# A DLRM tower on one core: fifteen fields looked up by one-hot products, low parts on VectorE, and a rearranged last stage

## The chip, the cores and the metric

The kernel runs on one core of a Trainium2 chip. The metric is the device time in microseconds (us) of one execution; the median of three runs is compared. Five engines work beside each other: TensorE (PE in the profile; PEld are its weight loads), VectorE (DVE), ScalarE (ACT), GpSimd (POOL) and SyncE (SP), which here only issues transfers. Each runs its own list of instructions in order and waits on semaphores.

## The reference

For each of 2048 samples the reference looks up one row of 64 numbers in each of 32 embedding tables, forms all products between pairs of the 32 rows, appends 16 dense numbers, and runs three dense layers:

```python
e = jnp.stack([tbl_f[ids[:, f]] for f in range(32)], axis=1)      # 2048 x 32 x 64
gram = jnp.einsum('bnd,bmd->bnm', e, e)
z = gram[:, rows, cols]                                           # 496 pairs, upper triangle
h = jnp.concatenate([z, dense_ctx], axis=1)                       # 512
h = jnp.maximum(h @ W_top1 + b_top1, 0.0)                         # 512
h = jnp.maximum(h @ W_top2 + b_top2, 0.0)                         # 256
y = h @ W_top3
```

Nine tables have 1000 rows, eight have 1250, thirteen have 12500 and two have 125000.

## The kernel before

The batch is cut into eight super tiles of 256 samples. A field's rows come in one of two ways.

**Gathered.** The large tables' fields are fetched by GpSimd with indirect DMAs of 128 rows each (line 316), two for a field and a super tile.

**Looked up.** The 16 smallest tables are kept on the chip, 125 partitions by 8 or 10 rows a partition (`SPAN`). VectorE compares the ids with row numbers and writes a one-hot tile for each of the 8 or 10 (line 628); TensorE multiplies the one-hot tiles with the table (line 383), two halves by 8 or 10 products, that is 16 or 20 products a unit. A unit is a field that is looked up. So that bf16 products give fp32 values, a table is split into three bf16 parts: ScalarE makes the high part (line 553), VectorE subtracts it (`take_high`, line 659), ScalarE makes the middle part (line 557), and a last subtraction leaves the low part (`low`). The low parts of even units are subtracted by GpSimd between its gathers (lines 301 to 304, placed by `LOW_BEHIND`), those of odd units by VectorE (line 662). The remainder of a table stands in one of three buffers (`residue`) until its low part is done. ScalarE copies each unit's result from PSUM (`keep_parts`, line 519).

**Head.** The first super tile's 16 units are looked up while the tables are split. On VectorE the order for unit u is: one-hot tiles of u+2, `take_high` of u+2, `low` of u+1. On ScalarE `middle(u)` stands ahead of `high(u+2)` and `keep_parts(u-1)`. TensorE runs a few products that nothing reads ahead of each unit (`stay_warm`).

**Steps.** A step s transposes the rows of super tile s in eight groups of four fields (`transpose_group`), which are drained to `emb_t`, and then forms the products of pairs (`gram_batch`, four batches in the first four of eight slots). Between groups and slots the units of super tile s+1 are looked up, as `TURN_UNITS` and `GRAM_UNITS` say, and in slots 4 to 7 the three layers of super tile s-1 are computed. ScalarE and VectorE fold each batch of products into `folded` (lines 512 and 613); then SyncE moves the folded products into `pairs` by 16 transfers (`MOVES`) and places the dense numbers by four more. VectorE keeps three one-hot tiles ahead of TensorE in a ring of four.

**Pace of the gathers.** Each gather waits for a mark: a point of TensorE's work (`pe_marks`, `mark_at`), half a super tile ahead of need (`LEAD`). The first half of a super tile's gathers thus has marks in the step two before, the second half in the step before.

**End.** Step 7 looks nothing up. Its transposes use four PSUM banks, drained by ScalarE (even groups) and VectorE (odd groups). Ahead of the last group 32 products keep TensorE busy. After its pair products come the layers of super tile 6, and then those of 7; ten of the last 16 moves are issued by SyncE and six by GpSimd, SyncE waits for all of them, issues the four dense placements, and layer 1 of super tile 7 waits for these.

## Time and profile before

| what | value |
|---|---|
| three runs | 507.99, 503.85, 507.16 us, median 507.16 |
| the profiled execution | 503.56 us; span from first to last instruction 501.7 us |
| busy | PE 418.7 us (83%), DVE 289.0 (58%), POOL 272.9 (54%), ACT 158.5 (32%) |
| lookup products (line 383) | 2272, on the ending chain for 36.9% of the span |
| granted TensorE clock, mean | 0.962 of full speed |

Busy time is an average over stages with different limits, so the stages are read apart: the head (up to 70 us), step 0 (to 136 us), steps 1 to 6 and the end (from 459 us). "Idle before, with the releaser" is time in which an engine had nothing under way, and what ended it; "issue" there means that the profile shows nothing it waited for. The ends of products are modelled.

### The profile page before, as it was taken

The numbers are of one execution on the slowest core, as the hardware profiler recorded it, in microseconds if no ns is written. First come the engines' busy times: TensorE is split into PE (matmuls) and PEld (weight loads), VectorE is DVE, ScalarE is ACT, GpSimd is POOL, SyncE is SP. The second block draws the span as 40 slices with busy tenths as digits, with TensorE's granted clock in tenths as the row PEclk, the third lists the DMA queues.
The fourth block names the chain that finished last, engine by engine and source line by source line (L and its number), as shares of the span: only waits on it lengthen the run. The fifth ranks groups of instructions, "written<-read, shape, count | busy, mean of one in ns | idle before, by whom it ended". The sixth has DMA issues, their size and how long they took to land.

```text
span 501.7 us, 13077 instructions
## 1 busy us (share of the span) xinstructions
PE 418.7 (83%) x5388; PEld 369.3 (74%) x5388; DVE 289.0 (58%) x1205; ACT 158.5 (32%) x311; POOL 272.9 (54%) x274
## 2 busy tenths in 40 slices
PE   4878664876897899789888989789988989899887
PEld 3766563765797788778786869778877878798865
DVE  4999962664667545775276617764486527732200
ACT  5545601321243213322342224322342233333122
POOL 6888876655546465656555556655665556400010
PEclk9987986988899999999999999999999999999999
DMA  4547131000122023101220123002210111001010
GB/s 105 148 142 216 26 98 22 22 23 22 38 67 77 21 61 93 35 21 45 78 66 21 27 59 103 20 21 60 77 52 20 39 43 24 20 21 26 3 43 2
DMA packets 21402, 26.43 MB, mean 53 GB/s; under 512 B 9825, under 2 KB 14145, under 8 KB 20465
## 3 DMA queue, kind: packets, MB, share of 16 engines
q1 hardware_dynamic: 12816, 16.93, 10.1%
q0 software_dynamic: 8384, 8.60, 8.8%
q8 instruction: 43, 0.70, 0.6%
q14 instruction: 15, 0.12, 0.1%
q10 hardware_dynamic: 144, 0.07, 0.0%
HBM read 21.30 MB, written 0.07 MB: 43 GB/s over the span
## 4 chain that ended last, share of the span: by engine, by line
PE 72%; issue 11%; POOL 10%; ACT 2%; SPq 1%; DMA 1%; another core or an unknown queue 1%; DVE 0%; POOLq 0%; DVEq 0%
PE turn_ps L383 37%; PE gram_ps L400 11%; PE mlp_ps L412 11%; POOL rows L316 8%; PE mlp_ps L354 5%; PE mlp_ps L422 4%; PE mlp_ps L357 2%; POOL split_sb L303 2%; SPq L213 1%; ACT parts L519 1%; PE gram_ps L436 1%; ACT h L507 0%; SPq L279 0%; PE mlp_ps L429 0%
## 5 line engine op out<-in xcount | busy, mean ns | idle before, releaser
L316 POOL DMA_INDIRECT rows<-tbl,index x256 | 259.6, 1014 | 165.7 <-issue 46.9
L628 DVE TENSOR_SCALAR onehot<-place,codes_sb 125x256 bf16<-125x256 f16 x1136 | 245.1, 304 | 50.0 <-PE turn_ps L383 43.4
L383 PE MATMUL turn_ps<-split_sb,onehot 125*128 125x192 bf16 x2272 | 220.2, 254 | 31.5 <-issue 18.2
L383 PEld LDWEIGHTS turn_ps<-split_sb,onehot 125*128 125x128 bf16 x2272 | 195.1, 101 | 42.6 <-issue 21.7
L519 ACT CAST parts<-turn_ps 128x384 bf16<-128x384 f32 x128 | 61.3, 480 | 170.3 <-PE turn_ps L383 151.7
L400 PE MATMUL gram_ps<-emb_t 64*64 64x64 f32 x2048 | 58.9, 229 | 25.7 <-issue 24.7
L400 PEld LDWEIGHTS gram_ps<-emb_t 64*64 64x64 f32 x2048 | 45.9, 137 | 39.6 <-issue 37.8
L613 DVE COPY_PREDICATED folded<-second_sb,gram_ps 128x512 f32<-128x512 int32 x32 | 23.2, 725 | 64.1 <-issue 32.6
L412 PE MATMUL mlp_ps<-pairs,w_sb 128*128 128x256 f32 x256 | 56.9, 380 | 1.0 <-DMA pairs<-dense 1.0
L606 DVE COPY y_room<-mlp_ps 1x256 f32<-1x256 f32 x8 | 5.0, 625 | 86.0 <-PE mlp_ps L429 86.0
L412 PEld LDWEIGHTS mlp_ps<-pairs,w_sb 128*128 128x128 f32 x256 | 48.0, 190 | 7.7 <-DMA pairs<-dense 1.5
L496 ACT COPY emb_t<-mlp_ps 128x512 f32<-128x512 f32 x58 | 34.3, 591 | 24.9 <-PE mlp_ps L354 14.5
L512 ACT COPY folded<-gram_ps 128x512 f32<-128x512 f32 x32 | 18.7, 585 | 62.6 <-PE gram_ps L400 62.6
L354 PE MATMUL mlp_ps<-ident_bf,parts 128*128 128x128 bf16 x360 | 26.5, 224 | 9.7 <-ACT parts L519 7.0
L354 PEld LDWEIGHTS mlp_ps<-ident_bf,parts 128*128 128x128 bf16 x360 | 22.6, 101 | 15.0 <-ACT parts L519 8.0
L422 PE MATMUL mlp_ps<-h,w_sb 128*128 128x256 f32 x128 | 30.3, 383 | 3.4 <-ACT h L507 3.4
L422 PEld LDWEIGHTS mlp_ps<-h,w_sb 128*128 128x128 f32 x128 | 23.7, 189 | 8.7 <-ACT h L507 5.4
L507 ACT ACTIVATE h<-mlp_ps,b_sb 128x256 f32<-128x256 f32 x32 | 13.4, 470 | 52.3 <-PE mlp_ps L412 40.3
L213 POOL DMA_DIRECT2D pairs<-folded x6 | 3.0, 520 | 39.8 <-DVE folded L613 39.8
L357 PE MATMUL mlp_ps<-ident_sb,rows 128*128 128x128 f32 x120 | 18.1, 272 | 0.8 <-issue 0.8
L368 PE MATMUL gram_ps<-head_half,picks_sb 32*125 32x256 f16 x32 | 7.6, 385 | 7.4 <-DVE head_half L668 3.9
L357 PEld LDWEIGHTS mlp_ps<-ident_sb,rows 128*128 128x128 f32 x120 | 13.3, 141 | 0.4 <-issue 0.4
(39 smaller groups left out, 124.5 us busy)
## 6 DMA issues: line engine op xcount, KB each, us to landing
place<-ids_scratch SPq DMA_DIRECT2D x6, 1000.0 KB
rows<-tbl,index POOLq DMA_INDIRECT x256
pairs<-folded SPq DMA_DIRECT2D x122, 32.0 KB
emb_t<-tbl SPq DMA_DIRECT2D x8, 250.0 KB
folded<-tbl SPq DMA_DIRECT2D x5, 312.5 KB
w_sb<-w SPq DMA_DIRECT2D x1, 1024.0 KB
y_room<-tbl SPq DMA_DIRECT2D x2, 312.5 KB
w_sb<-w SPq DMA_DIRECT2D x1, 512.0 KB
```

What stands on the lines that cost most here:

```text
L316: nc.gpsimd.indirect_dma_start(rows[:, s % 2, slot - UNITS, t, :], None, tables[f][:, :], bass.IndirectOffsetOnAxis(index[:, s, t, f:f + 1 ...
L354: last = nc.tensor.matmul(turn_bank[g % banks][:, k, :], parts[:, slot, a].rearrange("p t d -> p (t d)"), ident_bf[:], start=(a == 0), sto ...
L357: last = nc.tensor.transpose(turn_bank[g % banks][:, k, :], rows[:, parity, slot - UNITS].rearrange("p t d -> p (t d)"), ident_sb[:])
L383: last = nc.tensor.matmul(turn_ps[:, n % 2].rearrange("p k b -> p (k b)")[:, t * PARTS * DIM:(t + 1) * PARTS * DIM], onehot[:, n % RING, c ...
L400: last = nc.tensor.matmul(gram_ps[FIELDS * i:FIELDS * (i + SIDE), k % 2, t, u].rearrange("p h ij -> p (h ij)"), e.rearrange("p b f -> p (b ...
L412: last = nc.tensor.matmul(mlp_ps[:, o // 2, o % 2, :], w1_sb[:, jj, P * o:P * (o + 1)], pairs[:, parity, :, jj, :], start=(jj == 0), stop= ...
L422: last = nc.tensor.matmul(mlp_ps[:, 0, o, :], w2_sb[:, k, P * o:P * (o + 1)], h1[:, k, :], start=(k == 0), stop=(k == OT1 - 1))
L496: copy(emb_t[:, :, GROUP_F * g:GROUP_F * (g + 1)], turn_bank[g % banks].rearrange("p f b -> p b f")).then_inc(done, 1)
L512: nc.scalar.copy(folded[:, parity, :, :, BATCH_Q * k:BATCH_Q * (k + 1)].rearrange("p i j (q t) -> p (i j) q t", t=TILES), gram_ps[:, k % 2 ...
L519: nc.scalar.copy(parts[:, u], turn_ps[:, n % 2].rearrange("p k b -> p (k b)")[:, 0:TILES * PARTS * DIM] .rearrange("p (t a d) -> p a t d", ...
L613: nc.vector.copy_predicated(folded[:, parity, :, :, BATCH_Q * k:BATCH_Q * (k + 1)].rearrange("p i j (q t) -> p (i j) q t", t=TILES), secon ...
L628: last = nc.vector.tensor_scalar(onehot[:, n % RING, c, :], place[:, parity, u, :], codes_sb[:, CODE_AT[SPAN[u]] + c:CODE_AT[SPAN[u]] + c ...
```

## The change

The sixteenth unit (a table of 1250 rows) is no longer looked up but gathered, in all eight super tiles. All low parts are made by VectorE; the remainders use two buffers, not three. In slots 2 to 4 of a step one unit stands where slot 2 had two. In step 7 the transposes alternate between two banks (the lookup's), layer 1 of super tile 6 runs ahead of the last group of transposes, layer 2 of super tile 6 follows the pair products, and its layer 3 comes with 12 idle products before and after. The last 16 moves are split over SyncE (6), ScalarE (5) and GpSimd (5). The dense numbers of super tile 7 are loaded early into a tile of their own, and VectorE writes them into `pairs` by one predicated copy after the moves, in place of four transfers.

```diff
-WARM_FIRST, WARM_NEXT, WARM_LAST = 12, 4, 32
+WARM_FIRST, WARM_NEXT, WARM_LAST = 12, 4, 12
-LOOKED_UP = sorted(range(FIELDS), key=lambda f: (VOCAB[f], f))[:16]
+LOOKED_UP = sorted(range(FIELDS), key=lambda f: (VOCAB[f], f))[:15]
-PIECES = [(0, 4), (4, 8), (8, 12), (12, 16)]
+PIECES = [(0, 4), (4, 8), (8, 12), (12, 15)]
-GRAM_UNITS = [[7, 8], [9, 10], [11, 12], [13], [14], [], [], [15]]
+GRAM_UNITS = [[7, 8], [9, 10], [11], [12], [13], [], [], [14]]
-LOW_BEHIND = [6 + 4 * n for n in range((UNITS + 1) // 2)]
-SP_MOVES = 10
+SP_MOVES, ACT_MOVES = 6, 5
...
-        residue = [h1[0:TP].rearrange("p o b -> p (o b)"), pairs[0:TP, 0].rearrange("p i j q -> p (i j q)"),
-                   pairs[0:TP, 1].rearrange("p i j q -> p (i j q)")]
+        residue = [h1[0:TP].rearrange("p o b -> p (o b)"), pairs[0:TP, 0].rearrange("p i j q -> p (i j q)")]
+        last_bank = [turn_ps[:, 0], turn_ps[:, 1]]
-                     for h in range(2)] + [turn_ps[:, 0], turn_ps[:, 1]]
+                     for h in range(2)]
...
@@ SyncE, behind the load of second_sb and ahead of the weights @@
+            sp.dma_start(dense_mask[:], dense_cells).then_inc(last_dense_loaded, 16)
+            sp.wait_ge(last_dense_cleared, 1)
+            for jj in range(CHUNKS):
+                sp.dma_start(last_dense[HALF + jj:P:FIELDS + CHUNKS],
+                             dense[SUPERS - 1].rearrange("(a b) (i q) -> b a i q", b=CHUNKS, i=QUAD)[jj]
+                             ).then_inc(last_dense_loaded, 16)
...
@@ SyncE, rearrange_pairs @@
-                sp.wait_ge(pairs_moved, 16 * (len(MOVES) * s + own))
-                if own < len(MOVES):
-                    sp.wait_ge(moved_by_pool, 16 * (len(MOVES) - own))
+                if not place_dense:
+                    return
+                sp.wait_ge(pairs_moved, 16 * len(MOVES) * (s + 1))
-            rearrange_pairs(SUPERS - 1, 1, own=SP_MOVES)
+            rearrange_pairs(SUPERS - 1, 1, own=SP_MOVES, place_dense=False)
...
@@ GpSimd @@
-            def low(u):
-                pool.wait_ge(middle_split, u + 1)
-                nc.gpsimd.tensor_tensor(part(u, 2), table_rows(u, residue[u % len(residue)]), part(u, 1),
-                                        ALU.subtract).then_inc(table_split[0], 1)
-                        if made in LOW_BEHIND:
-                            low(2 * LOW_BEHIND.index(made))
-            for i, jq in MOVES[SP_MOVES:]:
+            for i, jq in MOVES[SP_MOVES + ACT_MOVES:]:
...
@@ TensorE, transpose_group: one wait per bank of two in step 7 as well @@
-                        pe.wait_ge(turned_by_dve, (g - 1) // 2 - 1)
+                        pe.wait_ge(turned_by_dve, (g - 1) // 2)
-                        pe.wait_ge(turned_drained, EMPTY + GROUPS * s + g // 2 - 1)
+                        pe.wait_ge(turned_drained, EMPTY + GROUPS * s + g // 2)
...
@@ TensorE, step @@
                     if not ahead and g == GROUPS - 1:
+                        for o in range(OT1):
+                            layer1_tile(s - 1, o, 1 - parity, turn - 1 + parity)
                         pe.wait_ge(second_copied, GRAM_EMPTY + GRAM_BATCHES * s)
                         stay_warm(WARM_LAST, last_warm)
...
@@ TensorE, after step 7 @@
-            for s in (SUPERS - 2, SUPERS - 1):
-                for o in range(OT1):
-                    layer1_tile(s, o, s % 2, s // 2)
-                layer2(s)
-                layer3(s)
+            layer2(SUPERS - 2)
+            pe.wait_ge(second_copied, GRAM_EMPTY + GRAM_BATCHES * SUPERS)
+            stay_warm(WARM_LAST, last_warm)
+            layer3(SUPERS - 2)
+            stay_warm(WARM_LAST, last_warm)
+            for o in range(OT1):
+                layer1_tile(SUPERS - 1, o, 1, None)
+            layer2(SUPERS - 1)
+            layer3(SUPERS - 1)
...
@@ ScalarE, in step 7 behind the drains, and after step 7 @@
+                if not ahead:
+                    layer1_half(s - 1, 0)
+                    layer1_half(s - 1, 1)
-            for s in (SUPERS - 2, SUPERS - 1):
-                layer1_half(s, 0)
-                layer1_half(s, 1)
-                layer2_drain(s)
+            act.wait_ge(second_copied, GRAM_EMPTY + GRAM_BATCHES * SUPERS)
+            for i, jq in MOVES[SP_MOVES:SP_MOVES + ACT_MOVES]:
+                move_cells(act, i, jq, 1).then_inc(moved_by_act, 16)
+            layer2_drain(SUPERS - 2)
+            layer1_half(SUPERS - 1, 0)
+            layer1_half(SUPERS - 1, 1)
+            layer2_drain(SUPERS - 1)
...
@@ VectorE, head @@
+            nc.vector.memset(last_dense[:], 0.0).then_inc(last_dense_cleared, 1)
             make_onehot(0, 1, 0, first=True)
+            low(0)
             for u in range(UNITS):
...
-                if u + 1 < UNITS and (u + 1) % 2:
+                if u + 1 < UNITS:
                     low(u + 1)
...
@@ VectorE, after step 7, ahead of both layer3_drain @@
+            dve.wait_ge(last_dense_loaded, 16 * (1 + CHUNKS))
+            dve.wait_ge(pairs_moved, 16 * (len(MOVES) * (SUPERS - 1) + SP_MOVES))
+            dve.wait_ge(moved_by_act, 16 * ACT_MOVES)
+            dve.wait_ge(moved_by_pool, 16 * (len(MOVES) - SP_MOVES - ACT_MOVES))
+            nc.vector.copy_predicated(pairs[:, 1].rearrange("p i j q -> p j i q"),
+                                      dense_mask[:].unsqueeze(2).unsqueeze(2).to_broadcast([P, CHUNKS, QUAD, QUADS]),
+                                      last_dense[:].unsqueeze(1).to_broadcast([P, CHUNKS, QUAD, QUADS])
+                                      ).then_inc(last_dense_placed, 1)
```

## Rows read from the trace of the kernel before

**Rows 1.** Busy time by stretch: start:end, length, then each engine's busy us (instructions), clock.
```profile
20.00:40.00 20.00, 12.77 (x119) 11.44 (x118) 20.00 (x61) 9.70 (x20) 16.73 (x16) 0.91 0.48 150
70.20:84.40 14.20, 5.65 (x55) 4.16 (x56) 1.13 (x5) 0.58 (x1) 9.44 (x10) 0.79 0.12 27
263.40:318.20 54.80, 48.10 (x656) 42.65 (x656) 32.30 (x148) 16.51 (x35) 31.95 (x33) 1.00 0.18 50
```

**Rows 2.** Timeline of VectorE in the head: start, duration, what, count.
```profile
22.10 1.65 DVE L628 TENSOR_SCALAR onehot<-place,codes_sb 125x256 bf16<-125x256 f16 x8
23.67 0.68 DVE L659 TENSOR_TENSOR pairs<-emb_t,split_sb 125x512 f32<-125x512 f32 x1
24.27 3.15 DVE L628 TENSOR_SCALAR onehot<-place,codes_sb 125x256 bf16<-125x256 f16 x8
...
42.63 2.20 DVE L628 TENSOR_SCALAR onehot<-place,codes_sb 125x256 bf16<-125x256 f16 x10
44.59 0.81 DVE L659 TENSOR_TENSOR pairs<-folded,split_sb 125x640 f32<-125x640 f32 x1
```

**Rows 3.** Timeline of GpSimd, head and start of step 0.
```profile
20.94 2.06 POOL L316 DMA_INDIRECT rows<-tbl,index  x1 [0.30 <-issue]
...
25.58 1.16 POOL L303 TENSOR_TENSOR split_sb<-pairs,split_sb 125x512 bf16<-125x512 f32 x1
...
62.00 1.40 POOL L303 TENSOR_TENSOR split_sb<-pairs,split_sb 125x640 bf16<-125x640 f32 x1
...
85.39 0.94 POOL L316 DMA_INDIRECT rows<-tbl,index  x1 [2.87 <-PE turn_ps L383]
```

**Rows 4.** Timeline of TensorE and, last, ScalarE: the head and the start of step 0.
```profile
43.55 3.41 PE L383 MATMUL turn_ps<-split_sb,onehot 125*128 125x192 bf16 x20
...
70.18 0.84 PE L354 MATMUL mlp_ps<-ident_bf,parts 128*128 128x128 bf16 x12 [1.16 <-issue]
...
73.88 0.25 PE L383 MATMUL turn_ps<-split_sb,onehot 125*128 125x192 bf16 x1
...
84.40 0.32 PE L383 MATMUL turn_ps<-split_sb,onehot 125*128 125x192 bf16 x1 [1.49 <-issue]
...
43.65 0.73 ACT L557 CAST split_sb<-pairs 125x640 bf16<-125x640 f32 x1
```

**Rows 5.** Timeline of a middle step: TensorE beside one gather (first row).
```profile
333.62 1.02 POOL L316 DMA_INDIRECT rows<-tbl,index  x1 [0.62 <-PE turn_ps L383]
...
329.32 0.63 PE L400 MATMUL gram_ps<-emb_t 64*64 64x64 f32 x24 [1.12 <-issue]
...
334.96 0.49 PE L400 MATMUL gram_ps<-emb_t 64*64 64x64 f32 x15 [0.43 <-issue]
...
339.22 1.82 PE L383 MATMUL turn_ps<-split_sb,onehot 125*128 125x192 bf16 x20
```

**Rows 6.** The chain that ended last, over the end: start, duration, what.
```profile
463.57 3.49 PE gram_ps L436 x32
...
475.49 0.58 SPq L213
...
481.18 1.83 DMA pairs<-folded
...
485.19 1.84 DMA pairs<-dense
...
487.07 7.17 PE mlp_ps L412 x32
```

**Rows 7.** The page's costliest groups: busy us, mean ns of one, idle before and its releaser.
```profile
L316 POOL DMA_INDIRECT rows<-tbl,index x256 | 259.6, 1014 | 165.7 <-issue 46.9
...
L519 ACT CAST parts<-turn_ps 128x384 bf16<-128x384 f32 x128 | 61.3, 480 | 170.3 <-PE turn_ps L383 151.7
...
L613 DVE COPY_PREDICATED folded<-second_sb,gram_ps 128x512 f32<-128x512 int32 x32 | 23.2, 725 | 64.1 <-issue 32.6
...
L213 POOL DMA_DIRECT2D pairs<-folded x6 | 3.0, 520 | 39.8 <-DVE folded L613 39.8
```

More of the change, by code:

```diff
@@ L36 @@
 UNITS = len(LOOKED_UP)
-FIRST_UNITS = 16
+FIRST_UNITS = 15
 GATHERED_FIRST = [sum(slot >= FIRST_UNITS for slot in range(g * GROUP_F, (g + 1) * GROUP_F)) for g in range(GROUPS)]
@@ L96, in slot_meaning, with build @@
     return rows, np.tile(second, (QUAD, SIDE))
-def build(nc, ids, tables, dense, w1, b1, w2, b2, w3, identity, second, looked_ids, head_ids, picks, codes, out):
+def build(nc, ids, tables, dense, w1, b1, w2, b2, w3, identity, second, dense_cells, looked_ids, head_ids, picks, codes, out):
     fp32, i32, bf16, fp16 = mybir.dt.float32, mybir.dt.int32, mybir.dt.bfloat16, mybir.dt.float16
@@ L496, in drain_turned, with part, table_rows @@
             copy(emb_t[:, :, GROUP_F * g:GROUP_F * (g + 1)],
-                 turn_bank[g % banks].rearrange("p f b -> p b f")).then_inc(done, 1)
+                 banks[g % 2].rearrange("p f b -> p b f")).then_inc(done, 1)
+        def part(u, which):
+            return split_sb[:, SPAN_AT[u]:SPAN_AT[u + 1], which, :]
+        def table_rows(u, flat):
+            return flat[:, 0:SPAN[u] * DIM].rearrange("p (c d) -> p c d", d=DIM)
         @block.scalar
@@ L556, in middle @@
                 act.wait_ge(high_taken, u + 1)
-                nc.scalar.copy(part(u, 1), table_rows(u, residue[u % len(residue)])).then_inc(middle_split, 1)
+                nc.scalar.copy(part(u, 1), table_rows(u, residue[u % 2])).then_inc(middle_split, 1)
             def store_ids():
@@ L726 @@
     out = nc.dram_tensor("out", (BATCH, 1), mybir.dt.float32, kind="ExternalOutput").ap()
-    build(nc, ids, tables, dense, w1, b1, w2, b2, w3, identity, second, looked_ids, head_ids, picks, codes, out)
+    build(nc, ids, tables, dense, w1, b1, w2, b2, w3, identity, second, dense_cells, looked_ids, head_ids, picks, codes, out)
     return run_bass_kernel_spmd(nc, [arrays], core_ids=[0]).results[0]["out"]
```

48 lines of the change are left out of this document (26 added, 22 removed).

## The prediction

> **What bounds the kernel now.** I read the busy table by stretch first, then the timelines of the head engine by engine, then one middle step, and last the chain of waits over the end. The table shows that the stages have different limits. From 20 to 40 us VectorE is busy 20.00 of 20.00 us [rows 1]: it sets the head. In a middle step TensorE is busy 48.1 of 54.8 us, VectorE 32.3 and GpSimd 32.0 [rows 1]: there TensorE sets the pace. Between them lies a stretch, 70.2 to 84.4 us, in which TensorE is busy 5.65 of 14.2 us and runs 55 products, waiting for nothing that the profile shows, while GpSimd runs ten gathers [rows 1]. At the end, layer 1 of super tile 7 waits for moves and dense placements [rows 6].
>
> The head repays a closer look. Eight one-hot tiles take VectorE 1.65 us, but 3.15 us where a GpSimd subtraction falls into them [rows 2, 3]: such a subtraction costs VectorE about 1.5 us, more than it would take VectorE to do it (0.68 us for 512 elements, 0.81 for 640 [rows 2]). And the last even low part ends at 63.4 us on GpSimd [rows 3], so that the head's last units run late; step 0 starts at 70.2 us [rows 4].
>
> **The change, part by part.** The sum is made against the profiled execution, 503.56 us, which is 3.6 us (0.7%) under the median of the runs, 507.16.
>
> *Head.* From 10.2 us (its second batch of one-hot tiles starts there) VectorE has left, with 15 units: one-hot tiles, 8 units at 1.57 us (start to start, [rows 2]) and 6 at 1.97, 24.4 us; `take_high`, 7 at 0.60 and 6 at 0.74 (the records overlap their neighbours by 0.07), 8.6; low parts, 9 at 0.60 and 6 at 0.74, 9.8. That is 42.8, with 0.8 for waits on `middle` at the start: the last low part is done at 53.8. Then come 1.8 us until unit 13 and the idle products are through, a lookup of 1.82 [rows 5] and 1.16 to the transposes [rows 4]: step 0 starts at 58.6, **11.6 us** earlier. With two remainder buffers `take_high(u)` waits for `low(u-2)`, which is ahead of it on the same engine: no cost. The chain low, lookup, `keep_parts`, `middle`, next-but-one low is 1.82 + 0.48 + 0.73 + 0.81, some 4 us per two units [rows 4, 5, 7], under VectorE's 5.5 to 6.9: covered, and uncovered only at TensorE's half clock, where a lookup takes 3.41 [rows 4]. Bounds: 4 us (that chain decides) to 13.
>
> *What comes back at the start of step 0.* The stretch from 73.9 to 84.4 us, in which TensorE trickles, ends 2.6 us after GpSimd falls silent at 82.5, when its gathers have reached a mark of TensorE's own [rows 3, 4]. In a middle step a single gather ending at 334.6 goes with a gap of 0.43 us among the pair products [rows 5]. I take it that gathers back to back hold up TensorE's supply of instructions. So it matters where GpSimd stands. A gather met by a VectorE subtraction takes 2.06 us instead of 1.0 [rows 3, 7], and there are now two subtractions for each unit, 1.2 to 1.5 us of each 2.8 to 3.4; I count two gathers a unit, so the 34 gathers of super tile 0 are done at about 54, no sooner than before. Then 18 more come at 1.25 us (0.94 and 0.30, [rows 3]) before the first mark of step 0 holds them: 76.3, and TensorE is free 2.6 later, at 78.9 instead of 85.1. Of the 11.6 us only 6.2 are then left, plus some 0.6 for products done meanwhile: **+4.8**. Bounds: +10 and, if the stretch goes, -12.
>
> The Trainium skill ("SBUF — State Buffer", Who interferes with whom) says that a VectorE instruction with two SBUF inputs contends with a GpSimd instruction that reads SBUF, and that whichever is first holds the shared port for its whole length. The gather of 2.06 us agrees with one half; by the other half subtractions would wait for gathers too, for which see the rivals.
>
> *Steps 0 to 6.* Each loses a unit of 20 products: 1.76 us (1.82 by the record, which overlaps its neighbour, [rows 5]), on TensorE's path: 7 x 1.76 = **-12.3**. Three bf16 products per field give way to one fp32 transposition, two products fewer, 0.1 us a step: taken as nothing. VectorE also loses ten one-hot tiles a step, off the path. The third one-hot unit made ahead must now wait for the ring until the lookup in slot 7; queued behind it on VectorE stands the layer 3 drain, for which the second transposes wait: 1.6 us later at most, behind a lookup and a group of transposes that cover it. If that cover were gone, up to 1.6 us a step.
>
> *Two more gathers a super tile.* GpSimd has 54.8 - 32.0 us of room in a step [rows 1]; the price is TensorE's gaps, between nothing and 1.12 us each [rows 5], for 14 gathers 0 to 16. Most gathers fall beside lookups or layers, where I see no gap, some third of them, as an estimate, beside pair products, so 5 x 0.43: **+2**.
>
> *End.* Layer 1 of super tile 6 (7.17 us [rows 6]) and 12 idle products (1.3) replace 32 (3.49): +5.0 ahead of the pair products; two banks instead of four make transposes wait for drains, estimated from the 0.48 us copy [rows 7] as +0.7. Behind the last fold there are now six issues on SyncE at 0.63 (ten took from 475.49 to 481.18), a landing of 1.83, and a predicated copy of 1024 elements, 1.45 by 0.725 for 512: 7.1 us instead of 11.6 [rows 6, 7]: -4.5. GpSimd's and ScalarE's five issues (0.52 each [rows 7], at most 0.63) fit beside. ScalarE's five stand ahead of `layer2_drain`, for which layer 3 waits: some 3.1 + 0.9 us, then layer 3 and 12 products, 6.4 in all, under 7.1. Behind VectorE's new waits stand only the two layer 3 drains. **+1.2**, bounds -2 to +3.
>
> *SyncE's five early loads* stand ahead of the weights, some 3 us in a queue whose loads are first used after step 0; the memset falls into VectorE's first wait. Nothing.
>
> Sum: -11.6 + 4.8 - 12.3 + 2 + 1.2 = -15.9, or 487.7 us against the profiled execution; the median would lie up to 3.6 above, so I say **489 us**.
>
> **The rivals.**
>
> *The trickle goes.* If the stretch from 73.9 us hung on how the head ended and not on gathers, it may not come back: -4.8 - 10 more, about 474 us. For it: 15 gathers ran as densely earlier without starving TensorE, which was waiting there anyway. Against: gap and gather go together in rows 5. Chance 0.17.
>
> *The head doesn't shorten as said.* The copying chain at half clock (3.41 + 0.48 + 0.73 + 0.81 and idle products, 6.5 us for two units) takes VectorE's place, or subtractions wait for gathers. Then the head gives 4 us and, GpSimd having caught up meanwhile, the trickle gives nothing back: about 491, to 497 with the extra waits. There is no sign of the second way in the `take_high` records, 0.68 and 0.81 us beside gathers [rows 2]. Chance 0.15. (It is what the rule of the Trainium skill's page above would allow.)
>
> *Slower.* Gathers become the bound: with 34 a super tile, runs of three back to back beside the pair products become long ones, and a stretch like that from 73.9 us, about 9 us lost (14.2 less 55 products at 0.09), comes up in the steps too. It decides from two such stretches on (489 + 18 = 507); in four of the seven steps it gives 525. For it: GpSimd's share rises. Against: marks still space the gathers, and GpSimd is idle 40% of a step [rows 1]. Chance 0.05.
>
> *The gain is swallowed.* The trickle runs to its upper bound and the extra gathers cost twice the estimate or more: 501 to 509. Chance 0.06.
>
> **How the numbers follow.** The forecast has a chance of 0.57, with its own range of 481 to 496. The range of all cases, 473 to 500, takes in the first two rivals (the first only just) and leaves out the last two (0.11) and the tails of the others, together about 2 in 10. About 1% is what a measurement of this kernel can tell from no change: under 502 counts as faster. Faster 0.88 (forecast, the first two rivals, bar a tail), within 1% 0.06, slower 0.06.
>
> **What would show it.** Step 0's first transposes near 58 to 59 us, and one-hot batches of 1.65 us throughout the head; TensorE's trickle from about 61 to 79 us with GpSimd in back-to-back gathers, ending when these meet a mark; middle steps of about 53.3 us; pair products of step 7 begun 5 to 6 us later within the step, and layer 1 of super tile 7 begun some 7 us after the last fold. The forecast is wrong if steps don't shorten (TensorE's supply, not its products, set them), if step 0 starts after 64 us, or if the trickle moves into the steps.

## The result, and the profile after

The changed kernel takes **535.55 us** (median of 10 runs, 531.71 to 541.26), the kernel before 503.82 (10 runs, 501.32 to 507.99): a ratio of 1.0604, 95% interval 1.0558 to 1.065. (The ratio leaves out three slow executions of the changed kernel, 539.84 to 541.26 us, which raise its median.) It is 6% slower, and the forecast of 489 us was wrong in sign. What came is the rival to which the prediction gave 0.05. The profiled execution took 539.25 us, its span 536.8.

The first transposes of each step, read off TensorE's timeline, cut the two spans into stages:

| stage | before, us | after, us | difference | predicted |
|---|---|---|---|---|
| head, to step 0 | 70.2 | 78.7 | +8.5 | -11.6 |
| step 0 | 65.5 | 60.9 | -4.6 | +3 |
| steps 1 to 6 | 323.6 | 352.7 | +29.1 | -9 |
| step 7 and the end | 42.4 | 44.5 | +2.1 | +1.2 |

(The predicted column splits the sum of the prediction by stage, with a unit's 1.76 us and a seventh of the gathers' +2 in each step.)

The busy time by stretch answers [rows 1]: start, end and length, then the busy us and instructions of TensorE, its weight loads, VectorE, ScalarE and GpSimd, then the granted clock. The stretches are the head, the start of step 0 and step 3.

```profile
20.00:40.00 20.00, 8.10 (x59) 6.55 (x59) 7.33 (x27) 4.45 (x9) 12.96 (x13) 0.66 0.42 143
78.70:92.00 13.30, 11.19 (x112) 10.56 (x113) 4.91 (x26) 2.90 (x6) 8.12 (x9) 0.80 0.10 23
262.10:320.30 58.20, 48.05 (x635) 42.09 (x636) 30.05 (x139) 15.89 (x33) 34.10 (x35) 0.97 0.17 47
```

In the head VectorE, which set it before with 20.00 of 20.00 us, is now busy for 7.33: something else sets the head. The start of step 0 runs better than before. And in a middle step TensorE is still busy for 48 us, although it has a unit less to do: its products have become longer in the trace, and 10 us of the step are idle.

The head's timeline, TensorE first, then GpSimd, VectorE and ScalarE (start, duration, engine, line, operation, count, and in brackets the idle time before and what ended it):

```profile
14.02 2.39 PE L380 MATMUL turn_ps<-split_sb,onehot 125*128 125x192 bf16 x16
...
18.14 0.24 PE L380 MATMUL turn_ps<-split_sb,onehot 125*128 125x192 bf16 x1 [0.30 <-issue]
...
23.10 0.37 PE L435 MATMUL mlp_ps<-ident_sb 128*128 128x128 f32 x1 [1.87 <-issue]
...
28.74 0.37 PE L435 MATMUL mlp_ps<-ident_sb 128*128 128x128 f32 x1 [1.75 <-issue]
...
26.43 0.95 POOL L316 DMA_INDIRECT rows<-tbl,index  x1 [0.30 <-issue]
27.68 0.94 POOL L316 DMA_INDIRECT rows<-tbl,index  x1 [0.30 <-issue]
31.88 0.94 POOL L316 DMA_INDIRECT rows<-tbl,index  x1 [3.26 <-remote]
...
15.21 1.66 DVE L645 TENSOR_SCALAR onehot<-place,codes_sb 125x256 bf16<-125x256 f16 x8
...
32.67 0.69 DVE L680 TENSOR_TENSOR split_sb<-h,split_sb 125x512 bf16<-125x512 f32 x1 [15.20 <-issue]
...
31.64 0.48 ACT L530 CAST parts<-turn_ps 128x384 bf16<-128x384 f32 x1 [17.41 <-remote]
```

VectorE's batch takes 1.66 us, as predicted for a GpSimd without subtractions (3.15 beside one, [rows 2]). But from 18 to 29 us TensorE runs one product at a time, with up to 1.87 us of idle time before one, waiting for nothing that the profile shows, while GpSimd issues a gather every 1.25 us without a pause. ScalarE's copy of the first lookup comes only at 31.64 us, and VectorE, which waits behind ScalarE, stands still for 15.20 us. It all resumes 3 us into a pause of GpSimd of 3.26 us, which is itself a wait for a lookup's mark. The products of that first lookup (first row) stand in the trace as ended at 16.41 us (ends are modelled), and ScalarE's copy waits for nothing else. By these records not only TensorE's next instructions come late, but also the signal that its products are finished. Before, a subtraction of 1.2 to 1.4 us and longer gathers broke up GpSimd's row [rows 3].

A middle step, GpSimd's gathers first, then TensorE, to be laid beside [rows 5]:

```profile
281.32 1.01 POOL L316 DMA_INDIRECT rows<-tbl,index  x1 [0.30 <-issue]
282.64 1.06 POOL L316 DMA_INDIRECT rows<-tbl,index  x1 [0.30 <-issue]
284.72 0.94 POOL L316 DMA_INDIRECT rows<-tbl,index  x1 [1.02 <-remote]
...
282.94 0.34 PE L397 MATMUL gram_ps<-emb_t 64*64 64x64 f32 x3 [0.42 <-issue]
283.69 0.30 PE L397 MATMUL gram_ps<-emb_t 64*64 64x64 f32 x3 [0.40 <-issue]
284.44 0.64 PE L397 MATMUL gram_ps<-emb_t 64*64 64x64 f32 x23 [0.45 <-issue]
...
286.55 4.62 PE L380 MATMUL turn_ps<-split_sb,onehot 125*128 125x192 bf16 x40
```

Pair products come by threes every 0.75 us; with no gathers near, 64 of them take 1.16 us (shown below). The 40 lookup products take 4.62 us, and 3.47 in the kernels without gathers. Here the loss comes from the clock: the rows below are the stretch of these pair products, that of the 40 lookup products, steps 1 to 6, and (last) steps 1 to 6 of the kernel before.

```profile
280.30:286.50 6.20, 4.22 (x80) 3.33 (x80) 3.57 (x19) 1.37 (x4) 3.74 (x4) 0.92 0.09 22
286.55:291.20 4.65, 4.65 (x47) 4.37 (x48) 3.82 (x18) 1.06 (x2) 1.89 (x2) 0.74 0.04 9
139.60:492.28 352.68, 300.71 (x3804) 263.94 (x3804) 176.16 (x801) 96.06 (x198) 184.98 (x187) 0.92 0.17 43
...
135.69:459.29 323.60, 287.51 (x3937) 256.35 (x3937) 189.10 (x861) 99.09 (x204) 175.04 (x176) 0.99 0.18 47
```

After pair products that kept TensorE busy for 4.22 of 6.20 us, the granted clock falls to 0.74 on average, between its two levels of 1.2 and 2.4 GHz. At the lower level (a granted clock of 0.50) 20 lookup products take 3.41 us [rows 4] instead of 1.82 [rows 5]. So a mean clock of 0.92 costs at most 8% of 352.7 us, 28 us, and one of 0.99 at most 3 (estimates from these rows): up to 25 us of what steps 1 to 6 lost is the lower clock that follows the stalls, and not the stalls themselves.

The page's groups answer [rows 7] (busy us, mean ns, idle before and what ended it), the last two rows from the kernel before:

```profile
L380 PE MATMUL turn_ps<-split_sb,onehot 125*128 125x192 bf16 x2112 | 224.2, 267 | 33.7 <-issue 19.0
...
L397 PE MATMUL gram_ps<-emb_t 64*64 64x64 f32 x2048 | 66.5, 240 | 31.8 <-issue 30.6
...
L383 PE MATMUL turn_ps<-split_sb,onehot 125*128 125x192 bf16 x2272 | 220.2, 254 | 31.5 <-issue 18.2
...
L400 PE MATMUL gram_ps<-emb_t 64*64 64x64 f32 x2048 | 58.9, 229 | 25.7 <-issue 24.7
```

2112 lookup products take 224.2 us, more than the 2272 of before (220.2), in part by the lower clock, and the pair products cost 66.5 us and 30.6 of idle time that nothing explains, against 58.9 and 24.7 before.

The end, from the chain that ended last, answers [rows 6]:

```profile
497.51 6.91 PE mlp_ps L411 x32
...
513.68 0.72 DVE folded L630
514.42 0.58 SPq L218
...
518.71 1.99 DMA pairs<-folded
...
520.78 1.33 DVE pairs L711
522.15 7.17 PE mlp_ps L411 x32
```

Layer 1 of super tile 6 stands ahead of the pair products, and from the last fold's end (514.40) to layer 1 of super tile 7 it is 7.8 us, where it was 11.6.

### The profile page after: what moved, and what is told of

Its sections match the earlier page's. It is cut to its first block, busy times and chain, and to the rows that moved or that the text cites. A ratio compares the mean times of both kernels' runs of the same rounds, so it can differ in the third digit from the quotient of the medians.

```text
span 536.8 us, 12651 instructions
## 1 busy us (share of the span) xinstructions
PE 430.8 (80%) x5210; PEld 374.6 (70%) x5210; DVE 265.2 (49%) x1133; ACT 152.2 (28%) x301; POOL 276.4 (51%) x281
## 3 DMA queue, kind: packets, MB, share of 16 engines
q0 software_dynamic: 8864, 9.09, 8.7%
## 4 chain that ended last, share of the span: by engine, by line
PE 66%; issue 17%; DVE 7%; another core or an unknown queue 5%; ACT 3%; SPq 1%; DMA 1%; ACTq 0%; DVEq 0%
PE turn_ps L380 37%; PE gram_ps L397 12%; PE mlp_ps L411 5%; PE mlp_ps L351 4%; DVE onehot L645 4%; PE mlp_ps L421 3%; PE mlp_ps L354 2%; DVE split_sb L680 1%; ACT h L518 1%; ACT parts L530 1%; SPq L218 1%; PE mlp_ps L428 1%; PE turn_ps L351 0%; DMA pairs<-folded 0%
## 5 line engine op out<-in xcount | busy, mean ns | idle before, releaser
L316 POOL DMA_INDIRECT rows<-tbl,index x272 | 273.6, 1006 | 195.5 <-issue 53.1
L380 PE MATMUL turn_ps<-split_sb,onehot 125*128 125x192 bf16 x2112 | 224.2, 267 | 33.7 <-issue 19.0
L645 DVE TENSOR_SCALAR onehot<-place,codes_sb 125x256 bf16<-125x256 f16 x1056 | 217.2, 293 | 54.8 <-PE turn_ps L380 37.5
L530 ACT CAST parts<-turn_ps 128x384 bf16<-128x384 f32 x120 | 57.3, 481 | 177.7 <-PE turn_ps L380 127.2
L397 PE MATMUL gram_ps<-emb_t 64*64 64x64 f32 x2048 | 66.5, 240 | 31.8 <-issue 30.6
L397 PEld LDWEIGHTS gram_ps<-emb_t 64*64 64x64 f32 x2048 | 50.4, 147 | 49.0 <-issue 48.1
L421 PE MATMUL mlp_ps<-h,w_sb 128*128 128x256 f32 x128 | 30.6, 385 | 10.2 <-ACT h L518 6.5
L351 PE MATMUL mlp_ps<-ident_bf,parts 128*128 128x128 bf16 x315 | 23.5, 226 | 9.7 <-ACT parts L530 6.1
L518 ACT ACTIVATE h<-mlp_ps,b_sb 128x256 f32<-128x256 f32 x32 | 13.4, 470 | 58.6 <-PE mlp_ps L411 23.4
L351 PEld LDWEIGHTS mlp_ps<-ident_bf,parts 128*128 128x128 bf16 x315 | 20.2, 101 | 13.7 <-issue 7.1
L435 PE MATMUL mlp_ps<-ident_sb 128*128 128x128 f32 x68 | 13.2, 322 | 7.5 <-issue 7.5
L435 PEld LDWEIGHTS mlp_ps<-ident_sb 128*128 128x128 f32 x68 | 9.7, 169 | 7.9 <-issue 7.9
```

The source lines that it names most:

```text
L316: nc.gpsimd.indirect_dma_start(rows[:, s % 2, slot - UNITS, t, :], None, tables[f][:, :], bass.IndirectOffsetOnAxis(index[:, s, t, f:f + 1 ...
L351: last = nc.tensor.matmul(banks[g % 2][:, k, :], parts[:, slot, a].rearrange("p t d -> p (t d)"), ident_bf[:], start=(a == 0), stop=(a == ...
L380: last = nc.tensor.matmul(turn_ps[:, n % 2].rearrange("p k b -> p (k b)")[:, t * PARTS * DIM:(t + 1) * PARTS * DIM], onehot[:, n % RING, c ...
L397: last = nc.tensor.matmul(gram_ps[FIELDS * i:FIELDS * (i + SIDE), k % 2, t, u].rearrange("p h ij -> p (h ij)"), e.rearrange("p b f -> p (b ...
L421: last = nc.tensor.matmul(mlp_ps[:, 0, o, :], w2_sb[:, k, P * o:P * (o + 1)], h1[:, k, :], start=(k == 0), stop=(k == OT1 - 1))
L435: nc.tensor.transpose(where, ident_sb[:], ident_sb[:])
```

## The experiments

Theory at the start: the two gathers more in a super tile starve TensorE of instructions in every step, and so do, in the head, the gathers that GpSimd's subtractions no longer break up. Rival: the fields moved from lookups to gathers are harmless, and the low parts or the end cost the time.

**Which part.** Four kernels do one part each.

`fifteen_units`, the kernel before with the sixteenth unit gathered:

```diff
-LOOKED_UP = sorted(range(FIELDS), key=lambda f: (VOCAB[f], f))[:16]
+LOOKED_UP = sorted(range(FIELDS), key=lambda f: (VOCAB[f], f))[:15]
...
-GRAM_UNITS = [[7, 8], [9, 10], [11, 12], [13], [14], [], [], [15]]
+GRAM_UNITS = [[7, 8], [9, 10], [11], [12], [13], [], [], [14]]
```

> The kernel before with one part of the change alone: 15 fields looked up, low parts and end as before. In the traces steps 1 to 6 of the whole change took 352.7 us against 323.6, though each has 20 products less (1.76 us). Theory (gathers starve TensorE): two more gathers a super tile make runs of gathers back to back denser, TensorE's instruction supply stalls, so this part alone gives about +25 to +30 us in the steps and a head shorter by some 2: 525 to 532 us against 503.8. Rival (an interplay with the other parts): steps of 53 us, 490 to 496.

538.61 us, ratio 1.0643 (1.0533 to 1.0754): this part alone gives the whole loss, some us more than expected.

`two_more_gathers`, the kernel before with all 16 units and two gathers more in super tiles 1 to 7, of rows that nothing reads:

```diff
+                        if s and slot in (UNITS + 5, UNITS + 11) and t == 1:
+                            ...
+                            nc.gpsimd.indirect_dma_start(spare_rows[...], None, tables[f][:, :],
+                                bass.IndirectOffsetOnAxis(index[:, s, t, f:f + 1], 0)).then_inc(spare_landed, 16)
```

> The kernel before, 16 lookups, with two additional gathers in each of super tiles 1 to 7, into a tile that nothing reads. It changes the number of gathers and nothing of the lookups. Theory (gathers starve TensorE): as much as fifteen units lose, without the 1.76 us that a lookup gives back: +30 to +40 us, 534 to 544. Rival (the order of lookups and their cover in slots 2 to 4, or VectorE's wait for the ring, is what costs the steps): 503 to 507.

533.34 us, 1.0595 (1.0531 to 1.0659). Two gathers a super tile that feed nothing cost 29 us. Its steps 1 to 5 take 60.1 us with 16 units, those of the changed kernel 60.2 with 15: **the unit that was taken out bought nothing**, and with 34 gathers the step no longer hangs on the number of TensorE's products.

`lows_on_vector`, the kernel before with all low parts on VectorE and two remainder buffers:

```diff
...
+            low(0)
...
-                if u + 1 < UNITS and (u + 1) % 2:
+                if u + 1 < UNITS:
                     low(u + 1)
```

> The kernel before with all low parts on VectorE and two remainder buffers, 16 units, end as before. Theory (GpSimd's subtractions broke up the gathers, and without them some ten gathers run back to back and TensorE gets no instructions from about 17 to 31 us): step 0 starts 8 to 12 us later than at 70.2, a part of it comes back in step 0 as GpSimd is ahead: 506 to 514 us. Rival (the late head of the whole change is due to 15 units): VectorE's own sum holds and step 0 starts near 62: 494 to 499.

499.52 us, 0.9919 (0.9888 to 0.9951): a gain of under 1%, below the theory's range and just above the rival's. Step 0 starts at 77.8 us, as late as in the changed kernel and with the same trickle in the head:

```profile
22.28 0.32 PE L373 MATMUL turn_ps<-split_sb,onehot 125*128 125x192 bf16 x1 [1.87 <-issue]
...
26.51 0.37 PE L426 MATMUL mlp_ps<-ident_sb 128*128 128x128 f32 x1 [1.71 <-issue]
```

But the gathers so issued are missing later, and step 0 takes 53.4 us instead of 65.5: the trickle was moved from step 0 into the head, and somewhat shortened. I had priced only what the head loses.

`end_alone`, the kernel before with the end of the changed one (two banks in step 7, layer 1 of super tile 6 moved up, 6, 5 and 5 moves, the predicated copy):

> The kernel before with the rearranged end alone (16 units, low parts as before). In the traces the end took 44.5 us from the start of step 7 against 42.4. Theory (the end costs by itself: layer 1 of super tile 6 ahead of the last transposes is longer than what the moves give back): +2 us, 505 to 507. Rival (its part is nothing, and what was seen came with gathers): 503 to 504.

505.79 us, 1.0041 (1.0013 to 1.007): the theory's 505 to 507.

**What in a gather.** From here on some kernels leave gathers out or change them; a step of 15 units is then compared with itself.

`after_few_gathers`:

```diff
                 for slot in range(begin, FIELDS):
+                    if s >= 2:
+                        continue
...
-                    pe.wait_ge(rows_landed[parity][g], 16 * TILES * (GATHERS_IN[g] * (turn + 1) + more))
+                    pe.wait_ge(rows_landed[parity][g], 16 * TILES * (GATHERS_IN[g] + more))
```

> The changed kernel without the gathers of super tiles 2 to 7 (their rows stay those of super tiles 0 and 1). Step 2 and later run with no gather beside them. Theory (gathers starve TensorE's instruction supply): the gaps without a releaser among the pair products vanish, the granted clock stays at full in these steps, and a step falls from 58 to 61 us to its products and real waits, about 48 to 50: 5 steps x 10 to 12 less, 475 to 490 us. Rival (15 units cost by their order, and gathers only happen to stand beside it): steps of 56 to 60, 520 to 535 us.

425.18 us (ratio to before 0.8446), below both ranges. A step without gathers, 251.3 to 293.7 us:

```profile
251.30:293.70 42.40, 42.40 (x636) 39.20 (x635) 29.65 (x137) 16.56 (x33) 0.00 (x0) 1.00 0.12 38
```

TensorE is busy every moment of 42.40 us, at a granted clock of 1.00, with the same 636 products that take 58 to 61 us beside 34 gathers. (TensorE's wait for the rows of later super tiles is left out with them; after_plain_moves below keeps that wait and has steps of 42.4 us too.) So a step of the kernel before, 42.4 + 1.76 = 44.2 us by estimate, as 16 units were not run without gathers, lost nearly 11 us of its 54.9 to gathers already. Of that the idle time shows only 6.7 [rows 1]; the rest is in the "busy" time of products that waited.

`after_short_gathers`, with an eighth of the rows:

```diff
-rows[:, s % 2, slot - UNITS, t, :], None, tables[f][:, :],
-bass.IndirectOffsetOnAxis(index[:, s, t, f:f + 1], 0),
+rows[0:MANY[s], s % 2, slot - UNITS, t, :], None, tables[f][:, :],
+bass.IndirectOffsetOnAxis(index[0:MANY[s], s, t, f:f + 1], 0),
```

> The changed kernel with 16 rows instead of 128 in each gather of super tiles 2 to 7 (the other 112 rows stay those of super tiles 0 and 1); as many gathers, at the same marks. If what starves TensorE is what a gather moves (its rows, its descriptors), steps 2 and later come near those without gathers, about 49 to 52 us: 480 to 500. If it is GpSimd's instruction itself, its issue or its 16 completions, steps stay near 58 to 61: 525 to 540.

539.41 us, as with 128 rows. The bytes don't matter. (The queue's packets stayed 8864, with 3.25 MB instead of 9.09, so this run alone doesn't clear the packets.)

`after_plain_moves`:

```diff
+                        if s >= 2:
+                            nc.gpsimd.dma_start(rows[:, s % 2, slot - UNITS, t, :], tables[f][0:P, :]).then_inc(
+                                rows_landed[s % 2][slot // GROUP_F], 16)
+                            continue
```

> The changed kernel, in which from super tile 2 on each gather is a plain DMA of the same queue and size (rows 0 to 127 of the table instead of the rows named by the index, so the output is another). Theory (what holds up TensorE's instructions is that GpSimd makes a transfer's descriptors, plain or indirect): 520 to 545. Rival (it is the indirect form, that is the reading of an index for each row): 425 to 470.

424.7 us in one run: **my theory fell**, and the rival holds, just under its range. The same queue moves the same packets and bytes, first row below; the second is one such move, on GpSimd for 0.54 us instead of 0.95; the third a batch of pair products beside them:

```profile
q0 software_dynamic: 8864, 9.09, 9.0%
...
268.36 0.54 POOL L317 DMA_DIRECT2D rows<-tbl  x1 [0.70 <-PE turn_ps L384]
...
267.99 1.16 PE L401 MATMUL gram_ps<-emb_t 64*64 64x64 f32 x64
```

Steps take 42.4 us, as with no transfer at all. Moves of this queue cost TensorE nothing; the indirect ones do. The Trainium skill ("DMA: Bandwidth & Descriptors", SWDGE vs HWDGE vs iDMA) says that software on GpSimd makes the descriptors of both forms; the queue's name and its equal packets agree, so that the making of descriptors as such is not what TensorE waits for.

`after_pool_work`:

```diff
+                        if s >= 2:
+                            ...
+                            nc.gpsimd.memset(pool_scratch[:, made % 4], 0.0).then_inc(pool_made, 1)
+                            continue
```

> The changed kernel, in which from super tile 2 on each gather is a GpSimd memset of 128x512 fp32 into a scratch tile, paced by the same marks, and no transfer (so the output is another). Theory (it is the making of descriptors, not that GpSimd is busy nor its waits on TensorE's marks): 420 to 435, as with no gathers at all (425.18). Rival (any GpSimd instruction of this length, or the waits): 480 to 540.

427.78 us in one run, as the theory had it: neither memsets on GpSimd (0.65 us each on average, where a gather takes 1.0) nor its waits on TensorE's marks cost anything.

**One by one, or in a row.** Open was why two more gathers cost 5 to 6 us of a step.

`after_every_second` (first line), `after_first_half` and `after_second_half` (the others) leave 17 of 34 gathers indirect:

```diff
+                        if s >= 2 and not (t == 0):
+                        if s >= 2 and not (TILES * (slot - begin) + t < 17):
+                        if s >= 2 and not (TILES * (slot - begin) + t >= 17):
                             nc.gpsimd.dma_start(rows[:, s % 2, slot - UNITS, t, :], tables[f][0:P, :])...
```

> The changed kernel, in which from super tile 2 on the second tile's gather of each field is a plain DMA of the same size (so the output is another); 17 indirect gathers a step remain, each followed by a plain move. A step takes 42.4 us with no indirect gather and about 60 with 34. Theory (it is their closeness: a gather alone between other work costs little, gathers that follow one another cost more each): steps of 43 to 47 us, 430 to 455. Rival (each costs the same 0.5 us): steps of about 51 us, 475 to 490.

> As after_every_second, but the first 17 gathers of a super tile stay indirect and the other 17 are plain, so that indirect gathers follow one another as in the changed kernel for half of a step (so the output is another). Theory (closeness): the half of a step that has them keeps its loss, steps of 48 to 52 us, 465 to 490, more than after_every_second. Rival (each costs the same): the same as after_every_second.

> As after_first_half with the halves exchanged: the last 17 gathers of a super tile are indirect (so the output is another). Theory (closeness): 455 to 490, and the two halves' losses add up to the 17.6 us by which a step of the changed kernel is above 42.4. Rival (each costs the same): the same as after_every_second.

435.91, 485.29 and 480.95 us, one run each. As many indirect gathers cost some 1 us of a step when a plain move stands between any two, and 9 us when they follow one another; the two halves' 9.1 and 8.9 add up to 18.0, beside the changed kernel's 17.8. The first fence has two lone gathers of after_every_second and the pair products beside them, 1.16 and 1.51 us for all 64; the second, of after_first_half, two gathers in a row, and the products after the second one, which come by fours and fives.

```profile
280.54 0.97 POOL L320 DMA_INDIRECT rows<-tbl,index  x1 [1.56 <-PE turn_ps L384]
...
285.44 0.98 POOL L320 DMA_INDIRECT rows<-tbl,index  x1 [0.30 <-PE gram_ps L401]
...
279.69 1.16 PE L401 MATMUL gram_ps<-emb_t 64*64 64x64 f32 x64
...
285.90 1.51 PE L401 MATMUL gram_ps<-emb_t 64*64 64x64 f32 x64
```

```profile
265.49 0.98 POOL L320 DMA_INDIRECT rows<-tbl,index  x1 [0.74 <-PE gram_ps L401]
266.78 0.95 POOL L320 DMA_INDIRECT rows<-tbl,index  x1 [0.30 <-issue]
...
266.85 0.37 PE L401 MATMUL gram_ps<-emb_t 64*64 64x64 f32 x5 [0.16 <-issue]
267.62 0.35 PE L401 MATMUL gram_ps<-emb_t 64*64 64x64 f32 x4 [0.40 <-issue]
```

From GpSimd's timelines I counted, over steps 1 to 5, the gathers that start less than 1.45 us after the one before ("close"). The loss is the step less 42.4 us, and less 1.76 more for each unit above 15. The clock is the mean granted over these steps; the last column takes off the most that it can have cost, the step times what the clock lacks of 1 (an estimate):

| kernel | indirect gathers a step | close | step, us | loss, us | loss per close one | clock | the same without the clock |
|---|---|---|---|---|---|---|---|
| after_every_second | 17 | 0 | 43.6 | 1.2 | | 1.00 | |
| after_first_half | 17 | 9.4 | 51.5 | 9.1 | 0.97 | 0.96 | 0.75 |
| after_second_half | 17 | 9.0 | 51.3 | 8.9 | 0.99 | 0.97 | 0.82 |
| seventeen_units (below) | 30 | 12.0 | 53.7 | 7.8 | 0.65 | 0.98 | 0.56 |
| seventeen_beside_no_gram (below) | 30 | 15.0 | 54.7 | 8.7 | 0.58 | 0.96 | 0.43 |
| before | 32 | 15.0 | 54.9 | 10.7 | 0.71 | 0.99 | 0.68 |
| two_more_gathers | 34 | 16.4 | 60.1 | 15.9 | 0.97 | 0.94 | 0.75 |
| after_short_gathers | 34 | 16.0 | 60.4 | 18.0 | 1.12 | 0.91 | 0.79 |
| after | 34 | 17.6 | 60.2 | 17.8 | 1.01 | 0.92 | 0.74 |
| after_beside_no_gram (below) | 34 | 20.8 | 58.4 | 16.0 | 0.77 | 0.91 | 0.52 |

A close gather costs 0.6 to 1.1 us of a step, a lone one close to nothing. The price rises from 0.7 to 1.0 between 32 and 34 gathers, and the lower clock can account for most of that: without its part the kernel before, two_more_gathers and the changed kernel lie at 0.68 to 0.75. What is left is lowest in the two kernels whose marks keep gathers from the pair products (0.43 and 0.52), so the place is another part:

`after_beside_no_gram` and `seventeen_beside_no_gram` take the pair products out of the weights by which the marks are spread:

```diff
-CHUNK_COST, TURN_COST, GRAM_COST, LAYER_COST, LAST_COST = 16, 60, 130, 350, 90
+CHUNK_COST, TURN_COST, GRAM_COST, LAYER_COST, LAST_COST = 16, 60, 0, 350, 90
```

> The changed kernel (535.55 us) with the weight of a gram batch set to 0 in the marks that pace the gathers. Theory (the place decides: the gram batches of one step took 12.1 us with gathers beside them and 4.6 us without): up to 7 us of a step come back, less what the gathers spill over, as 34 gathers of 1.25 us are 42 us and the step's other work is only 38 us: 500 to 520. Rival (the number alone): 528 to 540.

> seventeen_units (491.35 us) with the weight of a gram batch set to 0 in the marks that pace the gathers, so that no gather is released by a mark that lies ahead of a gram batch. Theory (a gather costs TensorE time only where TensorE's products are short, that is beside the gram batches, which lost about 3 us of a step of 53 us there; beside lookups and layers it costs nothing): 465 to 482. Rival (only the number of gathers in a step counts, wherever they stand): 487 to 495.

523.51 us (ratio to before 1.0402, 1.0366 to 1.0438) and 499.13 (0.9891, 0.9828 to 0.9954). The changed kernel gains 12 us, less than the theory's 15 to 35; seventeen_units loses 8, against both. Idle time among the pair products falls (30.6 to 18.2 us over the changed kernel), but the gathers bunch elsewhere: 20.8 and 15.0 close ones a step instead of 17.6 and 12.0. In seventeen_beside_no_gram the step is 1.0 us longer than in seventeen_units, no more than its clock of 0.96 instead of 0.98 can cost (1.1 us of 54). Keeping gathers out of one place only pays where it doesn't drive them together.

`after_spaced` and `seventeen_spaced` put a short GpSimd instruction behind every gather:

```diff
                         ).then_inc(rows_landed[s % 2][slot // GROUP_F], 16)
...
+                        nc.gpsimd.memset(pool_gap[:, made], 0.0)
```

> The changed kernel (535.55 us) with the same memset behind every gather. Theory A (any instruction between ends the hold): steps of 43 to 50 us, 430 to 480. Theory B (distance in time, still close): 515 to 540. If GpSimd itself becomes the bound, 34 gathers at about 1.6 us make steps of 54 us: 500 to 515.

> seventeen_units (491.35 us) with a GpSimd memset of 128x4 fp32 into a scratch tile behind every gather. With a plain move behind each gather the gathers stood 1.9 us apart, and the gram batches beside them took 1.16 us as if there were none. Theory A (any GpSimd instruction between two gathers ends the hold on TensorE): 440 to 465. Theory B (it is the distance in time, and 1.4 us is still close to the 1.25 us of the gathers that follow one another): 480 to 495.

535.21 us (1.056, 1.0469 to 1.0651) and 490.4 (0.9737, 0.9694 to 0.9781): no change against the kernels without it. Theory A fell, and both lie in theory B's ranges. The memset only filled the 0.30 us that stood between two gathers anyway:

```profile
283.40 0.95 POOL L317 DMA_INDIRECT rows<-tbl,index  x1 [1.17 <-PE turn_ps L383]
284.35 0.15 POOL L322 MEMSET pool_gap<- 128x4 f32 x1
284.66 0.95 POOL L317 DMA_INDIRECT rows<-tbl,index  x1 [0.15 <-issue]
```

The gathers still start 1.26 us apart. So another instruction between them is not enough; that leaves the time between them, or that it be a transfer, and these two were not told apart.

**The head.** `after_paced_head` holds super tile 0's gathers, two for each lookup after six free ones:

```diff
+HEAD_FREE = 6
...
+                        ahead = TILES * (slot - begin) + t - HEAD_FREE
+                        if s == 0 and ahead >= 0:
+                            mark = (lookup_ready, ahead // 2 + 1)
```

> The changed kernel with the gathers of super tile 0 held to the lookups of the head (two for each, after six free ones); nothing else. Theory (a run of some ten gathers back to back starves TensorE from 17.8 to 31 us): the early trickle vanishes, and VectorE's sum holds: step 0 starts near 60 us instead of 78.7. The gathers held back then crowd step 0, which loses a part of it again: 520 to 530 us against 535.6. Rival (the trickle is bound to that place in TensorE's program, the end of the first piece of code): step 0 starts at 75 to 80 us, 533 to 538.

537.25 us, 1.0673 (1.0594 to 1.0752). Step 0 starts at 60.8 us, two from the predicted 58.6, so the head's trickle is the gathers' work. With these gathers held, ScalarE's copy of the first lookup starts at 16.39 us, 0.04 after its products' recorded end, and not 15 us after it. But step 1 starts at 141.7 (139.6 in the changed kernel): the gathers held back crowd step 0. The time falls into the rival's 533 to 538, though the rival's reason (step 0 at 75 to 80 us) is refuted.

`seventeen_paced_head` is the same edit on seventeen_units:

> seventeen_units (491.35 us) with super tile 0's gathers held: six free, then two after each lookup. With 34 gathers a step the same edit brought the head from 78.7 to 60.8 us and step 0 gave it all back. Theory (30 gathers a step leave room, so that step 0 takes the held-back gathers at a part of what the head gains, 15 us): 478 to 487. Rival (step 0 gives all of it back again): 489 to 495.

496.59 us (0.986, 0.9802 to 0.9918), above both ranges and 5 us above seventeen_units, though the intervals of the two ratios touch; in the traces step 0 starts 6.7 us earlier and takes 12.6 longer.

**The change turned round.** `seventeen_units` looks up one field more instead of one less, and keeps the low parts on VectorE:

```diff
-LOOKED_UP = sorted(range(FIELDS), key=lambda f: (VOCAB[f], f))[:16]
+LOOKED_UP = sorted(range(FIELDS), key=lambda f: (VOCAB[f], f))[:17]
...
-GRAM_UNITS = [[7, 8], [9, 10], [11, 12], [13], [14], [], [], [15]]
+GRAM_UNITS = [[7, 8], [9, 10], [11, 12], [13], [14], [15], [], [16]]
```

> The kernel before with low parts on VectorE and a seventeenth unit (1250 rows) looked up instead of gathered: the change of 15 units turned round. Theory (each gather costs TensorE more in stalls than ten one-hot products cost): two gathers fewer a super tile take away what is left of gaps in a step, some 3 us, against 1.76 us for the lookup, and the head grows by 3.4: 496 to 502 us against 499.5 with 16 units and the same low parts. Rival (at 16 units the gathers are no longer dense enough to harm): 1.76 us x 7 and 3.4 more, 513 to 517 us.

**491.35 us**, 0.9748 (0.9677 to 0.982): faster than both kernels, though by 1.8 to 3.2% of the one before, and better than I expected. A step of it, to be read against the third of [rows 1]:

```profile
236.50:289.30 52.80, 49.10 (x680) 44.23 (x680) 33.99 (x157) 16.92 (x35) 30.32 (x31) 1.00 0.24 52
```

The trace has 24 products more than in the kernel before, and a step that is 2 us shorter.

## Why the prediction was wrong, step by step

*Two more gathers a super tile, +2: the step that failed.* This term was mis-sized about twentyfold. Steps 1 to 6 grew by 29.1 us, with 10.6 us less of lookups on paper: 39.7 us instead of 1.7. The working priced a gather by one gap of 0.43 us [rows 5], counted a third of them, and treated the gathers as single events. after_every_second shows that singly they are cheap; the price lies in gathers that follow at 1.25 us, and the trace of before had 75 such in five steps. The working also had no term for the clock, whose fall from 0.99 to 0.92 is up to 25 of the 39.7 us. Two readings pointed to the error beforehand. The group of pair products had 24.7 us of idle time put down to "issue" (their four batches a step take 1.16 us each when left alone, as after_plain_moves showed later). And 34 x 1.25 us is 42.5 us, nearly the length of a step's bare products, so there was no room to spread more of them; "GpSimd idle 40% of a step" spoke of the mean only.

*Steps 0 to 6, -12.3: not delivered.* The unit's products went, but two_more_gathers shows the same step with them. The prediction took TensorE's 48.1 busy us for work [rows 1]; nearly 4 of these were products held up by gathers. It had named this as the first thing that would make it wrong ("TensorE's supply, not its products, set them").

*Head, -11.6: it came out at +8.5, with its parts right.* One-hot batches take 1.66 us, subtractions on VectorE 0.69, and with the gathers held back step 0 starts at 60.8. What was missing is the mechanism that the prediction itself had read at the start of step 0: gathers back to back starve TensorE. It was applied there and not to the head, where the change takes away the subtractions that broke them up.

*What comes back at the start of step 0, +4.8: not as said.* The gathers that ran during the head's stall were not there to be caught up with, and step 0 became 4.6 us shorter. In the sum of head and step 0, lows_on_vector came to step 1 at 131.2 us against 135.7 before: the low parts on VectorE are a gain, but of the size of that difference, not of the head's arithmetic. The contention of subtractions with gathers (2.06 us for one of them, [rows 3]) did not come up in the head as counted, as VectorE mostly stood still. It was also read too widely: in the head of before thirteen gathers that began under a subtraction took 1.08 to 2.33 us, but twelve into which one fell took 0.94 to 1.04.

The Trainium skill ("SBUF — State Buffer", Who interferes with whom) says that a VectorE instruction with two SBUF inputs contends with a GpSimd instruction that reads SBUF, and that whichever issues first holds the shared ports for its whole length. The gathers that began under a subtraction agree. VectorE's record at 34.84 us reads 0.69 us, beside a gather from 34.48 to 35.55, as long as elsewhere: a wait of the subtraction is not seen in its duration.

*End, +1.2: right.* +2.1 by the stages, 42.8 us against 42.4 in the trace of end_alone, and +0.4% in end_alone's runs. Ahead of the last fold's end it took 5.9 us more (5.7 predicted), behind it 3.8 less (4.5 predicted); the predicated copy took 1.33 us for an estimate of 1.45. *SyncE's early loads, nothing:* no wait for the weights shows up.

*The rivals.* The mechanism of "slower" is what happened, at 0.05. It was put aside with "marks still space the gathers"; the marks do, but two and three at a time. Its point of decision (two stretches of 9 us) was wrong in form: the loss is spread over every step, 6.6 us in each with the unit that was taken out.

What remains open: by which path an indirect gather holds up TensorE's products and their signals; whether time between gathers or a transfer between them frees it; and why a close gather, the clock's part taken off, costs 0.43 us in one kernel and 0.82 in another. Gathers 1.9 us apart with nothing between were not tried, since 34 of them are 65 us, longer than a step.

## What to carry to other kernels

Before moving work onto a queue, measure what its neighbours would do with that queue empty: the loss already there (here 11 of 55 us) shows that they pay, and "busy" time hides part of it. It doesn't say what the next ones cost: two gathers on top of 32 raised it by 5 us, to 15.9, and up to 3 of these 5 lie in the clock that fell after the stalls. Price an instruction by how closely it follows the one before, not by itself, and when a second instruction in the queue is moved away, ask what it had kept apart. A single edit can be right about the engine it relieves and still lose on the one that has no wait to show.

## What the runs showed of the hardware

- Indirect gathers from GpSimd that start 1.25 us apart hold up TensorE: products of 64x64 came by threes every 0.75 us instead of 64 in 1.16 us, the head's products one by one with up to 1.87 us of idle time before one, and ScalarE's copy of a lookup 15 us after its products' recorded end. Plain moves of the same queue and size (0.54 us on GpSimd) and memsets (0.65 us) cost nothing; 16 rows a gather cost as much as 128.
- A gather with a plain move between it and the next cost near nothing (1.2 us a step for 17); a memset of 0.15 us between two gathers, which left them 1.26 us apart, changed nothing.
- Where TensorE starved, its granted clock was lower: 0.66 on average, between its two levels of 1.2 and 2.4 GHz, in the head from 20 to 40 us, where it had run 59 products (0.91 before, with 119); over steps 1 to 6 0.92 (0.99 before); and 1.00 in a step without gathers.
